# Ten of sixteen down products of a mixture of experts taken in three products of parts

## The edit

Ten chunks of each pair (positions 0 to 3 and 8 to 13 in the order of the steps) have their down product made of three products of float32r parts; positions 4 to 7, 14 and 15 stay plain fp32. For a split chunk ScalarE copies the slot to a high part one step after its Gelu (after VectorE's scaling where there is one), and GpSimd subtracts it to make the low part; TensorE waits for the low part. The second weights are split once: ScalarE makes the high parts in the last scan unit, in columns of chunks 0 to 7 and 14 to 15, and GpSimd the low parts after the last norm of that unit, in the place of the whole weights. The two other rings of the scan hold the high and low slots, and room that was spare holds the high weights.

```diff
@@ -92,6 +92,9 @@
 SCALED_FROM = len(ORDER)
 ORDER += [c for c in range(HIDDEN) if c not in ORDER]
 GROUPS = [(i, i + 1) for i in range(0, SCALED_FROM, 2)] + [(SCALED_FROM, HIDDEN - 1)]
+WHOLE = (4, 5, 6, 7, 14, 15)
+SPLIT_COLUMNS = ((0, 8), (14, 16))
+assert sorted(ORDER[i] for i in WHOLE) == list(range(8, 14))
 
 COLS = {}
 for _name, _width in [("tok_bias", 1), ("tok_g", 1), ("tok_b", 1), ("cls", 1)] + [
@@ -953,7 +956,7 @@
 ROUTE_WIDEN = 13
 ROUTE_LATE = (0, 2)
 SPLIT_W1_ACT, SPLIT_W1_POOL = ((6, 1), (6, 2), (6, 4), (6, 14)), ((6, 5), (6, 6), (6, 8), (7, 2))
-SPLIT_X = 10
+SPLIT_W2, SPLIT_X = (8, 11), 10
 
 ROUTES_PE = {(0, 8): (1, 0), (1, 7): (1, 1), (1, 8): (1, 2), (2, 5): (2, 0), (3, 5): (2, 1), (3, 8): (2, 2)}
 ROUTES_DVE = {(0, 7): (1, 0), (0, 14): (1, 1), (1, 1): (1, 2), (1, 2): (1, 3), (1, 3): (1, 4), (1, 5): (1, 5),
@@ -988,8 +991,11 @@
     def sb(name, shape, dt=F32):
         return ctx.enter_context(nc.sbuf_tensor(f"ex_{name}", shape, dt))
 
-    w1h, w1l = M.w1h, S.mw1_low
-
+    w1h, w2h = M.w1h, M.w2h
+    w1l, w2l = S.mw1_low, S.mw2_low
+
+    gl, gh = (nc.alloc_sbuf_tensor_at(f"ex_{x}", [P, HELD, T], F32R, offset=rings_at + i * RING * 2 * T * 4)
+              for i, x in enumerate(("gl", "gh")))
     g = rings[:, 2, 0:HELD * T].rearrange("q (k t) -> q k t", t=T)
     xh, xl = M.xh, M.xl
     MOST = max(count for _, count in BATCHES) * PAIR
@@ -998,8 +1004,8 @@
     selt, sc = sb("rt_selt", [NPART, MOST]), sb("rt_sc", [MOST, 8])
     more, wide = sb("rt_more", [P, EXP, MOST]), sb("rt_wide", [NPART, EXP, MOST])
     out_ps = M.conv_ps
-    E.s = s = signals(ctx, nc, "ex", w1_high=4, w1_low=4, xh=1, xl=1, up=N, gelu=N, scaled=N - SCALED_FROM, down=N,
-                      added=len(GROUPS) * PAIR)
+    E.s = s = signals(ctx, nc, "ex", w1_high=4, w2_high=2, w1_low=4, w2_low=2, xh=1, xl=1, up=N, gelu=N,
+                      scaled=N - SCALED_FROM, high=N - len(WHOLE), low=N - len(WHOLE), down=N, added=len(GROUPS) * PAIR)
     r = signals(ctx, nc, "rt", logits=1, weighed=1, shifted=1, exp=1, chosen=1, turned=1, taken=1, copied=1, spread=1, ready=1)
     E.r = r
     step = ctx.enter_context(nc.semaphore("rt_dve_step"))
@@ -1187,6 +1193,17 @@
         pool.wait_ge(s.w1_high.sem, quarter + 1)
         nc.gpsimd.tensor_tensor(w1l[:, at], S.mw1[:, at], w1h[:, at], ALU.subtract).then_inc(s.w1_low.sem, 1)
 
+    def split_w2_act(act, part):
+        act.wait_ge(S.experts_loaded, 16 * EXPERT_LOADS)
+        at = slice(SPLIT_COLUMNS[part][0] * D, SPLIT_COLUMNS[part][1] * D)
+        nc.scalar.activation(w2h[:, at], S.mw2[:, at], ACT.Copy).then_inc(s.w2_high.sem, 1)
+
+    def split_w2_pool(pool):
+        for part, (first, end) in enumerate(SPLIT_COLUMNS):
+            at = slice(first * D, end * D)
+            pool.wait_ge(s.w2_high.sem, part + 1)
+            nc.gpsimd.tensor_tensor(w2l[:, at], S.mw2[:, at], w2h[:, at], ALU.subtract).then_inc(s.w2_low.sem, 1)
+
     def split_x_act(act, n):
         act.wait_ge(M.nrm_x.sem, M.nrm_x.at(n))
         act.wait_ge(s.up.sem, s.up.at(n - 2))
@@ -1197,6 +1214,17 @@
         pool.wait_ge(s.up.sem, s.up.at(n - 2))
         nc.gpsimd.tensor_tensor(images(xl[:, n % 2]), x_of(n), images(xh[:, n % 2]), ALU.subtract)\
             .then_inc(s.xl.sem, 1)
+
+    def parts_to(n, i):
+
+        return n * (N - len(WHOLE)) + sum(x not in WHOLE for x in range(i + 1))
+
+    def wait_ready(eng, n, i):
+
+        if i >= SCALED_FROM:
+            eng.wait_ge(s.scaled.sem, s.scaled.at(n, i + 1 - SCALED_FROM))
+        else:
+            eng.wait_ge(s.gelu.sem, s.gelu.at(n, i + 1))
 
     def group_of(i):
@@ -1243,17 +1271,20 @@
             pe.wait_ge(s.added.sem, s.added.at(n, (j - 1) * PAIR))
             if (n, j) == (0, 0):
                 pe.wait_ge(r.ready.sem, r.ready.at(0))
-                pe.wait_ge(S.experts_loaded, 16 * EXPERT_LOADS)
+                pe.wait_ge(s.w2_low.sem, 2)
             elif (n, j) == (0, 1):
                 pe.wait_ge(M.log_x.sem, M.log_x.at(S.G - 2))
                 pe.wait_ge(M.log_f.sem, M.log_f.at(S.G - 1))
-        if i >= SCALED_FROM:
-            pe.wait_ge(s.scaled.sem, s.scaled.at(n, i + 1 - SCALED_FROM))
+        w = slice(ORDER[i] * D, (ORDER[i] + 1) * D)
+        k = (n * N + i) % HELD
+        out = out_ps[:, j % 2, 0:T]
+        if i in WHOLE:
+            wait_ready(pe, n, i)
+            mm = nc.tensor.matmul(out, S.mw2[:, w], g[:, k], start=(i == first), stop=(i == final))
         else:
-            pe.wait_ge(s.gelu.sem, s.gelu.at(n, i + 1))
-        w = slice(ORDER[i] * D, (ORDER[i] + 1) * D)
-        nc.tensor.matmul(out_ps[:, j % 2, 0:T], S.mw2[:, w], g[:, (n * N + i) % HELD], start=(i == first),
-                         stop=(i == final)).then_inc(s.down.sem, 1)
+            pe.wait_ge(s.low.sem, parts_to(n, i))
+            mm = three(out, w2h[:, w], w2l[:, w], gh[:, k], gl[:, k], i == first, i == final)
+        mm.then_inc(s.down.sem, 1)
 
     def step_pe(pe, n, i):
         if (n, i) != (0, 0):
@@ -1273,10 +1304,26 @@
         act.wait_ge(s.down.sem, s.down.at(n, i + 1 - HELD))
         nc.scalar.activation(g[:, u % HELD], up_ps(u), ACT.Gelu, bias=col(S, "moe_b1", ORDER[i]))\
             .then_inc(s.gelu.sem, 1)
+        if i and i - 1 not in WHOLE:
+            high(act, n, i - 1)
         if i == N // 2 + 1 and n + 1 < S.G:
             split_x_act(act, n + 1)
 
+    def high(act, n, i):
+
+        wait_ready(act, n, i)
+        k = (n * N + i) % HELD
+        nc.scalar.activation(gh[:, k], g[:, k], ACT.Copy).then_inc(s.high.sem, 1)
+
+    def low(pool, n, i):
+
+        pool.wait_ge(s.high.sem, parts_to(n, i))
+        k = (n * N + i) % HELD
+        nc.gpsimd.tensor_tensor(gl[:, k], g[:, k], gh[:, k], ALU.subtract).then_inc(s.low.sem, 1)
+
     def step_pool(pool, n, i):
+        if i not in WHOLE:
+            low(pool, n, i)
         if i == N // 2 + 2 and n + 1 < S.G:
             split_x_pool(pool, n + 1)
@@ -1359,8 +1408,7 @@
         M.ps, M.proj_ps, M.post_ps = ps, proj_ps, post_ps
 
         split_at = next_place(nc)
-        M.w1h = sb("w1h", [P, HIDDEN * D], F32R)
-        sb("late_room", [P, HIDDEN * D])
+        M.w1h, M.w2h = (sb(x, [P, HIDDEN * D], F32R) for x in ("w1h", "w2h"))
         M.xh, M.xl = (sb(x, [P, 2, T], F32R) for x in ("xh", "xl"))
         late_h, late_l = (nc.alloc_sbuf_tensor_at(f"late_{x}", [P, CH, TP], F32R, offset=split_at + i * CH * TP * 4)
                           for i, x in enumerate(("ph", "pl")))
@@ -1788,7 +1836,9 @@
                     if (2 * n + d, k) in SPLIT_W1_ACT:
                         E.split_w1_act(act, SPLIT_W1_ACT.index((2 * n + d, k)))
                     if not ahead:
-                        if k in ROUTE_ACT:
+                        if k in SPLIT_W2:
+                            E.split_w2_act(act, SPLIT_W2.index(k))
+                        elif k in ROUTE_ACT:
                             E.route_first_act(act, ROUTE_ACT.index(k))
                         elif k == SPLIT_X:
                             E.split_x_act(act, 0)
@@ -1932,6 +1982,7 @@
             for n, d in units:
                 unit(n, d)
             norm(LN_X, G - 2)
+            E.split_w2_pool(pool)
             for part in ROUTE_POOL:
                 E.route_first_pool(pool, part)
             late = {"norm_b": LN_B, "norm_ff": LN_FF, "norm_x": LN_X}
@@ -2424,7 +2475,7 @@
                               for i, x in enumerate(("wh", "wl")))
         S.tok_side = nc.alloc_sbuf_tensor_at("tok_side", [P, TOK_W - CH * D], F32, offset=at + 2 * CH * D * 4)
         S.late_pix = nc.alloc_sbuf_tensor_at("late_pix", [P, CH, TP], F32, offset=next_place(nc))
-        S.mw2 = sb("mw2", [P, HIDDEN * D])
+        S.mw2, S.mw2_low = twice_named(nc, ctx, "mw2", HIDDEN * D)
         S.rw, S.keys, S.pw = sb("rw", [P, NPART]), sb("keys", [B, NPART]), sb("pw", [NPART, EXP * D])
         S.dft, S.idft = sb("dft", [P, 2, 3 * MODES]), sb("idft", [P, L])
         S.stored = ctx.enter_context(nc.semaphore("stored"))
```

More of the change, by code:

```diff
@@ L978, in batch_of, with mixture @@
     return next(b for b, (first, count) in enumerate(BATCHES) if first <= n < first + count)
-def mixture(ctx, nc, S, M, rings):
+def mixture(ctx, nc, S, M, rings, rings_at):
     E = Shared()
@@ L1328, in mixture @@
     E.route_first_act, E.route_first_pool, E.routed_first = route_first_act, route_first_pool, routed_first
-    E.split_w1_act, E.split_w1_pool = split_w1_act, split_w1_pool
+    E.split_w1_act, E.split_w1_pool, E.split_w2_act, E.split_w2_pool = (
+        split_w1_act, split_w1_pool, split_w2_act, split_w2_pool)
     E.split_x_act, E.split_x_pool = split_x_act, split_x_pool
@@ L1345, in layers @@
         dt, dtx, bs, da, s, cen, b_in = S.dt, S.dtx, S.bs, S.da, M.s, M.cen, M.b_in
+        rings_at = next_place(nc)
         rings = sb("rings", [P, 3, RING * 2 * T])
@@ L1375, in layers @@
         extra = late_tokens(ctx, nc, S, M, A, B, yd, gl3, late_h, late_l)
-        E = mixture(ctx, nc, S, M, rings)
```

(1 more changed line is left out.)

## The computation

```python
def _L0_ffn_ref(x, router_w, W1, b1, W2, b2):
    ...
    expert_weights = jnp.einsum('bk,bke->be', topk_vals, pw[topk_idx])
    ...
    h = jax.nn.gelu(jnp.einsum('bsd,edf->ebsf', x, W1) + b1[:, None, None, :], approximate=False)
    out_e = jnp.einsum('ebsf,efd->ebsd', h, W2) + b2[:, None, None, :]
    return jnp.einsum('be,ebsd->bsd', expert_weights, out_e)
```

## Where the time went without the edit

| | before |
|---|---|
| median of 3 runs | 570.19 us (570.17 to 572.12) |
| the profiled execution | 575.52 us; span of its slowest core 573.7 us |
| TensorE (PE) busy | 509.0 us, 89% of the span |
| ScalarE (ACT) busy | 394.2 us, 69% |
| VectorE (DVE) busy | 445.8 us, 78% |
| GpSimd (POOL) busy | 306.8 us, 53% |
| fp32 down products (L1255), 128 records, two for each product | 53.0 us |
| Gelu (L1274), 64 | 35.6 us |

### Profiler output for the unedited kernel

One profiled execution on the slowest core, in us unless ns is written; L12 is line 12 of the kernel. 1 busy time (PEld: TensorE's weight loads), 2 busy tenths in 40 slices (PEclk: granted clock), 3 DMA queues, 4 the chain that ended last, 5 costly groups with the idle time before them and its releaser, 6 DMA issues. The chain is left out here.

```text
span 573.7 us, 6577 instructions; the slowest of 8 cores (568.2 to 573.7 us)
## 1 busy us (share of the span) xinstructions
PE 509.0 (89%) x1994; PEld 287.9 (50%) x1994; DVE 445.8 (78%) x545; ACT 394.2 (69%) x685; POOL 306.8 (53%) x217
## 2 busy tenths in 40 slices
PE   7896979989998889999879899988589999999895
PEld 3543534545554444444435444443246767777673
DVE  4347899899998999999999999999994526345423
ACT  3365794797687779678787858887446667845624
POOL 0105698379876885886895699689542101100002
PEclk8897999999998999999999999999989899999999
DMA  8417242205415201600700510430003940000001
GB/s 232 146 37 174 87 141 87 85 3 170 140 66 135 94 0 23 205 0 3 203 23 1 171 57 0 146 101 0 2 1 98 315 173 2 1 1 0 1 3 56
DMA packets 11715, 45.64 MB, mean 80 GB/s; under 512 B 1607, under 2 KB 3724, under 8 KB 11168
## 3 DMA queue, kind: packets, MB, share of 16 engines
q1 hardware_dynamic: 11246, 44.60, 25.0%
q10 hardware_dynamic: 434, 0.63, 0.4%
HBM read 44.21 MB, written 1.01 MB: 79 GB/s over the span
## 5 line engine op out<-in xcount | busy, mean ns | idle before, releaser
L1862 POOL TENSOR_TENSOR mb_rings<-scan 128x788 f32<-128x788 f32 x127 | 226.4, 1803 | 44.1 <-DVE mb_rings L1956 22.1
L1493 PE MATMUL mb_ps<-mb_rings,ident 128*128 128x394 f32 x512 | 193.6, 500 | 6.1 <-ACT mb_ps L1705 6.1
L1956 DVE TENSOR_TENSOR_SCAN mb_rings<-mb_ps,mb_rings 128x788 f32<-128x788 f32 x106 | 189.7, 1790 | 7.7 <-ACT mb_ps L1675 7.5
L1675 ACT ACTIVATE mb_ps<-scan,neg_a 128x394 f32<-128x394 f32 x212 | 116.9, 583 | 70.2 <-DVE mb_rings L1956 67.4
L1967 DVE TENSOR_TENSOR mb_rings<-mb_rings,mb_ps 128x788 f32<-128x788 f32 x128 | 121.7, 951 | 7.3 <-PE mb_ps L1484 3.4
L1493 PEld LDWEIGHTS mb_ps<-mb_rings,ident 128*128 128x128 f32 x512 | 95.6, 193 | 58.6 <-issue 11.8
L1484 PE MATMUL mb_ps<-mb_bc,sel 96*128 96x394 bf16 x128 | 43.4, 339 | 38.6 <-DVE mb_rings L1967 38.4
L1484 PEld LDWEIGHTS mb_ps<-mb_bc,sel 96*128 96x128 bf16 x128 | 12.4, 97 | 90.7 <-DVE mb_rings L1967 81.2
L1255 PE MATMUL mb_conv_ps<-mb_rings,mw 128*128 128x394 f32 x128 | 53.0, 504 | 0.0
L1956 DVE TENSOR_TENSOR_SCAN mb_rings<-scan,mb_rings 128x788 f32<-128x788 f32 x22 | 50.9, 2312 | 0.1
L1274 ACT ACTIVATE mb_rings<-mb_ps,cols 128x394 f32<-128x394 f32 x64 | 35.6, 590 | 19.3 <-PE mb_ps L1218 19.2
(11 more groups left out here) (326 smaller groups left out, 763.2 us busy)
## 6 DMA issues: line engine op xcount, KB each, us to landing
scan<-b_rows SPq DMA_DIRECT2D x31, 788.0 KB, 7.7
scan<-in_modes_w SPq DMA_DIRECT2D x4, 2048.0 KB
late_pix<-in_pixels SPq DMA_DIRECT2D x2, 1176.0 KB, 11.3
mw<-in_moe_w SPq DMA_DIRECT2D x2, 1024.0 KB
tk_pix<-in_pixels SPq DMA_DIRECT2D x2, 588.0 KB, 10.3
out<-fi_res SPq DMA_DIRECT2D x4, 197.0 KB, 3.3
tk_pix<-in_pixels SPq DMA_DIRECT2D x2, 392.0 KB, 7.7
scan<-b_rows SPq DMA_DIRECT2D x1, 591.0 KB, 4.8
```

What stands on the lines that cost most here:

```text
L1493: mm = nc.tensor.matmul(y_ps[:, half, 0:T], S.ident[:], hc[:, k % RING, half], start=False, stop=(k == NS - 1), skip_group_check=(n + d > 0))
L1675: return nc.scalar.activation(out, dt[:, d, half], ACT.Exp, scale=S.neg_a[:, d, half, k:k + 1])
L1862: nc.gpsimd.tensor_tensor(db[:, k % RING], dtx[:, d], bs[:, k].unsqueeze(1).to_broadcast([P, 2, T]), ALU.mult).then_inc(s.db.sem, 1)
L1956: nc.vector.tensor_tensor_scan(hst[:, k % RING].rearrange("q h t -> q (h t)"), decays.place(S, (n, d, k)), db[:, k % RING].rearrange("q h ...
```

## Measured

The kernel needs nearly the same time, 0.29% more.

| | before | after |
|---|---|---|
| median of the runs | 571.64 us (10 runs) | 573.75 us (10 runs) |
| ratio | | 1.0029, 95% interval 1.0016 to 1.0042 |
| the profiled execution | 575.52 us, span 573.7 us | 573.80 us, span 571.7 us |
| mixture stage, first up product to last add, all 8 cores | 99.0 to 99.8 us | 98.7 us |

The account below looks back on a forecast made before the run. The prediction took TensorE to bound the mixture stage and summed 570.2 us before, less 4.6 us saved on down products, plus 1.5 us lost at bursts and the first chunk, to 567.1 us, range 564.8 to 570.9 us.

Parts of the forecast that it names:

- The bound of the stage: Mixture stage, about 435 to 534 us: TensorE, busy 98.78 of 99 us, sets the pace.
- The saving: Down products on TensorE: 0.55 us in parts against 0.66 plain, about 0.115 us for each of 40 chunks, 4.6 us.
- Preparing the second weights: Last scan unit: the split falls there and in idle time of ScalarE and GpSimd, and was given no price.
- The loss: Mixture stage: added copies and subtractions fit on ScalarE and GpSimd overall; 1.5 us lost at bursts and the first chunk.
- bursts: ScalarE, 480 to 500 us: about ten copies bring 16.07 us to 21.5, above TensorE's 19 or so; mostly hidden.
- the first chunk: First split chunk of the mixture stage: it waits for GpSimd behind the routing weights; its cost is within the 1.5 us.
- The strongest way to the other side: Mixture stage: ScalarE, its copies also waiting for VectorE's scaling, becomes the bound; 40 x 0.25 us exposed, 10 us, 575.6 us.
- The reference for the sum: Whole kernel: the time before the change from which the forecast was counted, 570.2 us.

Follow-up runs that it names:

- added work only: The changed kernel with its copies, subtractions and waits kept but every down product in plain fp32: ratio 1.0060 to the kernel before, stage 100.7 us.

## Afterwards

### Why the prediction was wrong

**The main cause.** The change took 4 to 5 us from TensorE and gave it all back, and more, because GpSimd's 40 subtractions of 1.04 us hold VectorE up. With the subtractions cut from 394 to 8 columns (TensorE read other numbers in their place) and every copy and wait kept, the mixture stage fell from 98.7 to 93.8 us and the kernel went from 0.29% slower to 0.51% faster than before. VectorE's scalings of 128 x 197 numbers took 335 ns on average before the change, 518 ns after it and 319 ns with the short subtractions.

**The bound of the stage: right.** The prediction said that TensorE sets the pace between 435 and 534 us, since it was busy for 98.78 of 99 us. That held for the kernel before, and with the products alone changed TensorE was still busy for 92.03 of 93.0 us. It didn't hold with the added work: after the change TensorE was busy for 93.11 of 98.7 us and waited for the rest.

**The saving: right.** The prediction took 0.66 us for a plain fp32 down product and 0.55 us for three products of parts, and 4.6 us for 40 chunks; its terms are rounded, and their difference of 0.11 us would give 4.4. With only the products changed, without copies and subtractions, the kernel was 0.81% faster (0.51 to 1.11%), which is 4.6 us, and the stage took 93.0 us, 4.1 us less than the 97.1 us estimated for before. Preparing the second weights, which the prediction gave no price, cost nothing that shows: outside the stage a core spends 470.5 us after the change and 470.9 before.

**The loss: the step that failed.** The prediction summed the added work engine by engine, found 88.5 us on ScalarE and 47 us on GpSimd in a stage of 94.4 us, said that both fit, and put 1.5 us on bursts and on the first chunk. The loss was 5.7 us: the stage took 98.7 us, and 93.0 us with the same products but without copies and subtractions. The sums themselves came out as 80.99 us on ScalarE, whose operations overlap at their ends, and 52.28 us on GpSimd, and both did fit. A sum for each engine can't show the loss, as the engine that suffered, VectorE, was given no work at all: its busy time in the stage went from 42.92 to 55.04 us. What GpSimd does to VectorE was a term that the prediction left out. The parts of the 5.7 us, by kernels that take one thing away (such differences needn't add up exactly):
- 0.8 us is what remains with short subtractions: ScalarE's copies, at one place where a Gelu comes late behind four of them. The bursts that the prediction feared on ScalarE are real but small.
- 0.9 us goes when TensorE no longer waits for copies and subtractions (stage 97.8 us), most of it at the first chunk, 0.6 us. This is what the prediction had seen of GpSimd.
- About 4.0 us, the rest, is what the subtractions do to others. In the trace a pair of scalings takes 0.54 us beside an idle GpSimd and 1.71 us beside running subtractions. ScalarE's copies of scaled chunks wait for them 6.1 us in all (0.5 us with short subtractions) and so start about 2 us apart instead of one step of 1.1 us; VectorE's adds then come late, and TensorE waits for a free bank. By the starts of its up products beside those of the kernel with the products alone, TensorE lost 1.7, 0.5 and 1.6 us at three waits for adds, the first and the last of them between two pairs, and 0.4 us at a wait for ScalarE in a layer norm. With the four scaled chunks of each pair back in plain fp32, 24 chunks split in all, the loss was 1.6 us, less than the 24/40 of 5.7, 3.4 us, that a price by the chunk would give. With ten other chunks of each pair split, none of them scaled, the loss was 13 to 14 us, which was not expected: there the subtractions met the last pair's layer norms.

An add can come late because VectorE's own held operations stand before it, or because ScalarE's copies, and the down products behind them, are late. How the 4.0 us divide between the two was not separated.

What the trace shows, a VectorE operation held until a GpSimd operation ends, is what the Trainium skill states in SBUF — State Buffer, section Who interferes with whom: VectorE in a 2-port mode, which `tensor_scalar` can enter, contends with GpSimd for a pair of ports, and whichever of them issues first has it for its whole instruction. By the same section an operation with two SBUF inputs contends with one of GpSimd that reads SBUF, and one with at most one SBUF input outside these modes doesn't contend. The trace agrees on each side: the `tensor_scalar` scalings grew from 335 to 518 ns; a sum of two SBUF inputs took 1.31 us beside a subtraction in the kernel with ten other chunks split, and 0.63 us before; and the adds, with one input in PSUM and one in SBUF, stayed at 415 and 413 ns. Which mode the scalings ran in the profile doesn't tell.

**The strongest way to the other side: half right.** The prediction named ScalarE as the next bound, with copies that wait for VectorE's scaling, 10 us exposed and 575.6 us. The copies did wait for the scaling, and the kernel did get slower. But ScalarE was not the bound: with its work unchanged and the subtractions short, 0.8 us were lost and the kernel was 0.51% faster than before.

**The reference for the sum.** The forecast of 567.1 us started from 570.2 us, the median of three runs of before; ten runs had a median of 571.64. Of the 6.6 us between the forecast and the measured 573.75, 1.4 us lie there, 4.2 us in the loss (5.7 in place of 1.5), and the last microsecond is not accounted for, though half of it fits the saving of 4.1 us by the stage. The profiled execution of before, however, had a stretch of 10 to 15 us on each core at a granted clock of 0.81 in this stage, which its other runs, by their spans, seem to lack: their mean span is 568.0 us against its 570.4. Whoever compares only the two traces finds the stage 0.3 to 1.1 us shorter after the change, while the kernel is 1.7 us slower.

### What to carry to other kernels

Before work goes to an idle GpSimd, look at what VectorE does in the same microseconds: its SBUF-to-SBUF scalings here stood still until a GpSimd operation that ran beside them was over, and what waits for them in order (here copies, adds and TensorE's banks) pays. Price such a move by the chain of the engines, not by the sum of each. And when a saving is to be proved, run it alone first: products only, and added work only, told more here than the two traces, whose clocks differed.

### What the runs showed of the hardware that was not expected

- A VectorE scaling of 4 x 11 numbers took 0.94 us beside a GpSimd subtraction of about 1 us that began 0.11 us earlier, against 0.22 us before the change: what it pays is the rest of the other operation, not a share of its own size.
- From the end of a pause of TensorE of 2.56 us (in the kernel with ten unscaled chunks of each pair split) the granted clock was 0.50 for about three microseconds, the lower of the two levels, and products started 0.33 us apart instead of 0.18. After the change itself, where TensorE's longest pause was 1.43 us, the clock was 1.00 through the stage.
- The kernel before, busy for 98.78 of 99 us, had 10 to 15 us on each core at a clock of 0.81, between the levels, in its profiled execution; the kernel with the products alone, busy for 92.03 of 93.0 us, had 1.00 throughout on all eight. What decides between them the runs don't show.
